# Choosing the next group's experts ahead of this group's ranks and rows

**Profile.** The page is one execution under the profiler, slowest core; times in us unless marked ns, Lnnn a source line. Parts: engine busy times, 40 slices in busy tenths (PEclk is TensorE's granted clock), DMA queues, the critical chain, the costliest instruction groups (busy, mean ns, idle before and its releaser), DMA issues. The chain is left out here.

```text
span 1196.0 us, 24813 instructions
## 1 busy us (share of the span) xinstructions
PE 963.4 (81%) x9121; PEld 687.4 (57%) x9121; DVE 729.0 (61%) x2271; ACT 535.7 (45%) x848; POOL 505.5 (42%) x566
## 2 busy tenths in 40 slices
PE   5813888865776776699999277989999989989998
PEld 1202666643554554466666146778777778856665
DVE  6752788876566554487777465555555546535653
ACT  2433777642233332466666334445544446332221
POOL 4300365567566554255555575454453351011110
PEclk9956999967788876899999768888878889999999
DMA  8423544332122224333333211111111220023331
GB/s 253 170 65 124 145 139 141 104 140 73 49 62 65 60 62 133 83 121 122 118 124 107 80 41 32 37 39 35 39 39 33 74 55 19 12 72 99 99 90 35
DMA packets 84742, 101.35 MB, mean 85 GB/s; under 512 B 36144, under 2 KB 57456, under 8 KB 83856
## 3 DMA queue, kind: packets, MB, share of 16 engines
q1 hardware_dynamic: 55088, 77.88, 21.4%
q0 software_dynamic: 8192, 16.79, 4.8%
q10 hardware_dynamic: 21344, 5.12, 2.6%
HBM read 64.88 MB, written 30.67 MB: 80 GB/s over the span
## 5 line engine op out<-in xcount | busy, mean ns | idle before, releaser
L1006 POOL TENSOR_TENSOR moe_h_lo<-moe_hid,moe_h_hi 128x512 f16<-128x512 f32 x78 | 90.5, 1161 | 103.6 <-ACT moe_h_hi L1159 98.5
L1678 ACT ACTIVATE split_table<-attn_psT 128x1024 f32<-128x1024 f32 x64 | 65.4, 1023 | 140.2 <-PE attn_psT L1563 132.5
L1153 ACT ACTIVATE moe_act_g<-moe_psG,split_unscale 128x512 f32<-128x512 f32 x110 | 75.5, 686 | 82.3 <-PE moe_psU L1088 36.4
L1741 DVE TENSOR_REDUCE split_table<-attn_psN 128x16 f32<-128x1024 f32 x62 | 75.7, 1222 | 54.3 <-PE attn_psN L1539 37.1
L1263 DVE SCALAR_TENSOR_TENSOR moe_hid<-moe_psU,split_to_hidden,moe_act_g 128x512 f32<-128x512 f32 x110 | 81.2, 749 | 43.2 <-ACT moe_act_g L1153 43.2
L1575 PE MATMUL attn_psO<-heads_vheads,split_table 128*64 128x18 f32 x2048 | 77.2, 214 | 8.8 <-issue 8.7
L1159 ACT ACTIVATE moe_h_hi<-moe_hid 128x512 f16<-128x512 f32 x110 | 68.4, 621 | 28.2 <-DVE moe_hid L1263 21.2
L1000 POOL DMA_INDIRECT scratch_xs<-cell_xn,res_row x64 | 62.7, 980 | 42.7 <-DVE res_row L1257 25.5
L1575 PEld LDWEIGHTS attn_psO<-heads_vheads,split_table 128*64 128x64 f32 x2048 | 69.1, 139 | 19.2 <-issue 17.9
L1000 POOL DMA_INDIRECT scratch_xs<-moe_xn,res_row x64 | 63.2, 988 | 39.7 <-DVE res_row L1257 22.2
L1558 PE MATMUL attn_psT<-attn_queries,attn_keys 64*128 64x128 f32 x640 | 71.1, 336 | 3.0 <-issue 2.4
(11 more groups left out here) (277 smaller groups left out, 2746.3 us busy)
## 6 DMA issues: line engine op xcount, KB each, us to landing
mlstm_vals<-in_values SPq DMA_DIRECT2D x16, 544.0 KB, 3.8
mlstm_keys<-in_keys SPq DMA_DIRECT2D x16, 512.0 KB, 3.7
scratch_ys<-cell_h SPq DMA_DIRECT2D x26, 256.0 KB, 2.0
res_x<-in_x SPq DMA_DIRECT2D x16, 256.0 KB, 6.2
early_ctxT<-in_ctxT SPq DMA_DIRECT2D x16, 256.0 KB, 6.4
attn_in_ctxT<-attn_in_ctxT ACTq DMA_DIRECT2D x64, 64.0 KB
scratch_x<-split_table SPq DMA_DIRECT2D x16, 256.0 KB, 2.3
out<-raw_keys SPq DMA_DIRECT2D x32, 128.0 KB, 2.3
```

What stands on the lines that cost most here:

```text
L1006: pool.tensor_tensor(h_lo[u % 3][c][:, :], hid[u % 2][c][:, :], h_hi[u % 3][c][:, :], ALU.subtract).then_inc(lo_done[c], 1)
L1153: act.activation(act_g[c][:, :], psG[c][:, :], ACT.Silu, scale=sw.unscale[:, 0:1]).then_inc(silu_done, 1)
L1678: act.activation(probT[i % 2][:, :, :, :, :].rearrange("p r b m q -> p (r b m q)"), psT[:, :], ACT.Exp).then_inc(prob_done, 1)
L1741: v.tensor_reduce(peak[:, :, 2 * i:2 * i + 2, :], plain_bank(g, i)[:, :].rearrange("p (r b m t) -> p r b m t", r=HR, b=2, m=HM), AX.X, ALU ...
```

**Starting point.**

| | us |
|---|---|
| median of 3 runs | 1199.45 |
| lowest and highest | 1197.45, 1200.61 |
| the profiled execution | 1197.86 |
| its span in the trace | 1196.0 |

**Computes.**

```python
shared_out = silu(xf @ sw1) * (xf @ sw3) @ sw2
logits = xf @ router_w.T + experts_bias
rw, sel = jax.lax.top_k(logits, 2)
rw = softmax(rw)
cw = (one_hot(sel, 8) * rw[..., None]).sum(axis=1)
eo = silu(xf @ w1[e]) * (xf @ w3[e])          # for each expert e
moe_out = sum over e of cw[:, e] * (eo[e] @ w2[e])
x = x + moe_out + shared_out
```

**Patch.** VectorE chooses for group g+1 before it normalises group g+2 and makes the rows of group g, and no longer after them. TensorE gets waits to match: the logits of a group wait for the ranks of the group before to be read, and the count of group g waits until VectorE has read the logits of group g+1 (of the last group: until an earlier sum).

```diff
             def route(g):
                 pe.wait_ge(x_hi_done, ONE + g + 1)
                 pe.wait_ge(either_done, ONE + g)
+                if g >= 2:
+                    pe.wait_ge(placed, ONE + g - 1)
...
             def count_(g):
                 pe.wait_ge(either_done, ONE + g + 1)
                 pe.wait_ge(placed, ONE + g)
+                if g + 1 < GROUPS:
+                    pe.wait_ge(gap_done, ONE + g + 2)
+                else:
+                    pe.wait_ge(added, ONE + g - 2)
...
                 if g < 2:
                     cell.next_statistics(v, GROUPS - 2 + g)
+                if g + 1 < GROUPS:
+                    choose(g + 1)
                 if g + 2 < GROUPS:
                     normalise(g + 2)
                 place_(g)
                 ins = carry(g)
                 if g + 1 < GROUPS:
                     step(ins)
-                    choose(g + 1)
                 else:
                     ins.then_inc(either_done, 1)
                 low_part(g)
```

**Forecast.** The prediction took a ring of ScalarE, VectorE and TensorE to bound the steady rounds. A loss of 0.3 to 0.8 us in about eleven rounds, taken as 5 us with later stages unchanged, gave 1204.5 us, range 1195 to 1211.

**Outcome.** Change in run time: +0.54%.

| kernel | median us | lowest to highest | runs |
|---|---|---|---|
| before | 1199.32 | 1193.95 to 1205.09 | 16 |
| changed | 1205.84 | 1202.18 to 1209.73 | 15 |

The changed kernel takes 1.0054 times as long (95% interval 1.0039 to 1.0069), so it is slower by 6.5 us. Its profiled execution took 1204.72 us, with a span of 1202.8 us.

The account below looks back on a forecast made before the run.

Parts of the forecast that it names:

- the 5 us: Loss taken for the whole kernel over about eleven steady rounds, out of 3 to 9 us.
- the choice pushes the normalisation, and with it the next turn, later, and no one gains by the earlier choice: Steady round: normalisation starts 2.04 us later, the turn 0.79 us later; ranks come no sooner, freed time becomes waiting for ScalarE.
- 0.3 to 0.8 us a round over about eleven steady rounds: Steady rounds: loss from the turn's 0.79 us later start, part of it perhaps absorbed; 3 to 9 us in all.
- The step from the turn's later start to a longer round: TensorE to ScalarE: the turn comes 0.79 us later, so each steady round grows by 0.3 to 0.8 us.
- the forecast bounds: Loss of 0.3 to 0.8 us in each steady round.
- that wait cost nothing of its own: TensorE's count waits a little for the new logits, within the same time as the turn's 0.79 us delay.
- The wait put down to "remote": VectorE's idle of about 3.1 us before the ranks, its end unnamed; kept open a faster kernel, about 1190 us, chance 0.2.

**Why the prediction was right in its number and wrong in where the time goes.**

The kernel was forecast at 1204.5 us and took 1205.84 us. The sum agreed and its terms didn't: the 5 us were put on the eleven steady rounds, where none is found, and the first rounds were put at nothing, where 5.3 us are. That the two are alike in size is luck.

- **Right: the choice pushes the normalisation, and with it the next turn, later, and no one gains by the earlier choice.** In the second round the choice stood from 273.81 to 275.93 us ahead of the normalisation, and the turn followed that at 277.02. The wait ahead of the ranks fell from 34.1 to 4.8 us between 300 and 450 us of the span, and the waits ahead of the low parts rose from 19.8 to 50.6 us: the freed time went into another wait.
- **Wrong: "0.3 to 0.8 us a round over about eleven steady rounds".** The eleven rounds from the ranks of group 4 to those of group 15 took 142.02 us in both kernels, and between 141.40 and 142.84 us in three more kernels, two with the old order in these rounds and one with the new. The step from the turn's later start to a longer round failed. Before, ScalarE took the turn's result 1.80 us after the turn's start; with the later start it took it after 0.70 us. With the new order in rounds 4 to 15 alone the kernel took 1194.33 us against 1192.90 us (ratio 1.0017, 0.9997 to 1.0036), and those rounds 141.61 us.
- **What covered that loss is GpSimd's scatters.** In the steady rounds of both kernels the ranks start 1.4 to 2.1 us after the last scatter of the group before. That makes a second ring. In the kernel before, from the ranks of group 8 to those of group 9, it is 1.18 us from the ranks to the first scatter, 9.87 us for the eight of them and 1.86 us to the next ranks: 12.91 us, the whole round. Beside it VectorE had 2.9 us of idle time, and the 2.1 us of the choice fitted in. With half of the scatters left out, the old order took 1165.28 us and the new one 1186.10 us: the change then costs 20.8 us, 0.76 us of it in each steady round, and ScalarE takes the turn's result 0.63 us after the turn's start with the old order (404.51 to 405.14 us). So the forecast bounds fit rounds without this ring; in the full kernel the ring left them no room to show.
- **Missed: the first five rounds, which hold 5.3 us.** The time from the stage's first copy to the ranks of group 4 went from 63.45 to 68.78 us. In rounds 0 and 1 TensorE already waited 2.83 us for the normalisation, and the choice's 2.1 us came through nearly whole: 12.28 to 14.16 us and 9.91 to 11.88 us, together 3.85 us. Not all of that goes through the normalisation. With the normalisation put ahead of the choice the turn of group 2 was 0.94 us late instead of 1.87, as TensorE's count waited for the choice. The prediction had that wait cost nothing of its own. Rounds 2 to 4 lose 1.48 us together, within what single traces differ by. There the long round of the kernel before (19.50 us, two groups scattered without a gap) becomes two, of 14.98 and 19.32 us, with one of 8.44 us between. With the old order in the last of these rounds it took 15.90 us. The rows show gate, choice, count, normalisation and turn in one line there, but the granted clock was lower too, so how the 3.4 us split is open. With the old order in rounds 0 to 3, the new order in round 4 cost nothing (12.77 us against 12.82). With the new order in the first five rounds alone the kernel was 1.0042 times as long (1.0015 to 1.0068), with it in the first four 1.0017 times (0.9997 to 1.0038).
- **The wait put down to "remote" was left open, and it was the key.** It was used only as room for the choice. Asking what ends it (a time fixed to the last scatter, in round after round) would have pointed at GpSimd in the steady rounds, and at the early rounds, where this wait is missing, as the ones to price.

The main cause of the measured 6.5 us is the choice in front of the normalisation and of TensorE's count in rounds 0 to 4 (5.3 us in the trace, 3.85 of them in rounds 0 and 1). The rest has no cause found: from the ranks of group 15 to the end the traces of the kernels with all scatters take 732 to 746 us, so a difference of one or two us there says nothing.

**What to carry to other kernels.**

Price a change to a loop in its first rounds apart from its steady ones: the slack that a slower ring gives the steady rounds may not be there yet in the first, as here. When moved work fills a wait, find what ends that wait, and check what stands behind the moved work in each engine's order; taking part of a neighbour's load away (here half of the scatters) can show which ring holds the round. Compare stretches and not only totals: with the normalisation put ahead of the choice the kernel was as slow (ratio 1.0062), but 4.3 us of it lay in the steady rounds.

**What the runs showed of the hardware that was not expected.**

TensorE's results reach other engines late while GpSimd issues indirect scatters. In steady rounds of the kernel before the last scatter of a group ends at 404.26 and 417.20 us, and the next ranks start at 406.16 and 419.06, 1.9 us later both times, though the count that they read was recorded as done at 403.28 and 415.83. The first of the two:

```profile
403.09 0.19 PE L1049 MATMUL moe_psRK<-moe_before,moe_in_every 128*128 128x32 bf16 x1
403.30 0.96 POOL L1000 DMA_INDIRECT scratch_xs<-moe_xn,res_row  x1 [0.31 <-issue]
...
406.16 0.19 DVE L1252 TENSOR_TENSOR moe_rank<-moe_psRK,moe_in_region 128x32 f32<-128x32 f32 x1 [2.94 <-remote]
```

In the changed kernel, while two groups were scattered without a gap, one group's second gate started at 315.25 us for products recorded by 305.0; the granted clock was 1.00 from 304 to 310 us and 0.50 only behind that. The group's first gate, at 308.18 us for products recorded by 303.7, was late before the clock fell. With half of the scatters left out both effects vanish (ranks right behind the normalisation, no round over 13.0 us) and the old order runs in 0.9692 of the time, although GpSimd's own scatters took only 9.85 us of a 12.9 us round (407.35 to 417.20). How the scatters hold TensorE up isn't known; no run here separates their issue from their transfers.

During that stretch TensorE's recorded starts first run on at 0.11 us apart (310.98 to 312.68) and then fall to 0.70 us. A queue that has filled up in front of a slow engine would look like that, but no run here tests this reading. The Trainium skill gives TensorE a queue of 64 instructions (TensorE: Matmul & The Clock Gate, section "Architectural detail: the array is 16× 32×32, not 1× 128×128"). No run here measures its depth.
